# Cross attention in half batches: two key heads on two row groups of the array, and the first keys placed by a selection product

### What does this kernel compute?

```
# x (32,56,256), ctx (32,1500,256), mask (32,56,1500), all zeros here
q = (x @ Wq + bq)         # 8 key heads x 4 groups, head size 8
k = (ctx @ Wk + bk)       # 8 key heads
v = (ctx @ Wv + bv)
scores = q @ k^T / sqrt(8) + mask
out = softmax(scores) @ v
x = layernorm(out @ Wo + bo + x)
# then an RWKV layer, a latent attention with an MLP, a second RWKV layer
```

### Which lines change?

The pipeline now moves in half batches: 8 stages of 12 steps, each with two of the four pairs of key heads. One row tile belongs to one head (or half to each), with 48 array rows; the two heads of a pair lie at array rows 0 and 64, and their products alternate. The count of row units (168), exponentials (96) and value products stays; the count of row products is 288 (192 before), of score products 384 of 224 columns (192 of 448 before). The maxima are exchanged 8 times instead of 4, in two DMAs each. Each exponential has one of four probs buffers (before, halves of two). The keys of batch 0 and its queries of the first half are spread by products with a selection matrix of zeros and ones (18 products for the keys, 6 for the queries) and copied from PSUM by ScalarE and VectorE; the later ones go through memory as before. The key and value products of batch 1 move behind the first row units, the mask is loaded in two parts, and nine products on a constant tile stand at the start of TensorE. The zeroing of the queries is gone.

```diff
-EARLY_ROWS = 10
-ROWS_AT = {9: 3, 10: 4, 11: 3, 0: 4, 1: 4, 2: 3, 3: 4, 4: 4, 5: 4, 6: 4, 7: 4, 8: 1}
-OTHERS_AT = {1: [("den", -1, 0)], 2: [("turn", 1, 0), ("turn", 1, 1)], 3: [("kv", 3, 0)], 4: [("out", -1, 0)],
-             5: [("kv", 3, 1)], 8: [("kv", 3, 2)]}
+EARLY_ROWS = 6
+ROWS_AT = (2, 2, 1, 2, 2, 1, 2, 2, 1, 2, 2, 2)
+ROW_ORDER = (0, 4, 1, 5, 2, 6, 3)
 NEG_STEP = 9
...
+def others_at(s, t):
+    b = s // 2
+    if s < -1:
+        return []
+    if s % 2 == 0:
+        return {1: [("den", b - 1, 0)], 3: [("kv", b + 2, 0)], 4: [("out", b - 1, 0)], 5: [("kv", b + 2, 1)],
+                8: [("kv", b + 2, 2)]}.get(t, [])
+    first = [("kv", 1, FIRST_KV_STEPS.index(t))] if s == -1 and t in FIRST_KV_STEPS else []
+    return first + {2: [("turn", b + 1, 0), ("turn", b + 1, 1)]}.get(t, [])
...
+def row_runs(i):
+    runs = []
+    for h in range(2):
+        first = (i - 3 * h) * P
+        if not 0 <= first < QC:
+            continue
+        at, end = max(first, HALF * h), min(first + P, HALF * h + PW)
+        while at < end:
+            j = (at - HALF * h) // QW
+            room = min(end, HALF * h + (j + 1) * QW) - at
+            place = at - first
+            width = next(w for w in (128, 64, 32) if place % w == 0 and room >= w)
+            runs.append((h, j, slice(at, at + width), slice(place, place + width)))
+            at += width
+    return runs
...
+    k_scr = nc.dram_tensor("k_scr", [2, NS, KD, S], BF16).ap()
...
-        q = [sb(f"q{b}", [P, NJ, PW], BF16) for b in range(B)]
+        q = [sb(f"q{b}", [P, 2, QC], BF16) for b in range(B)]
...
-        probs = [sb(f"probs{i}", [TT, NJ // 2, 2, 2, QW]) for i in range(2)]
+        probs = [sb(f"probs{i}", [TT, 2, 2, QW]) for i in range(PROBS)]
...
+        def place_queries(pe):
+            pe.wait_ge(place_in, 32)
+            pe.wait_ge(q_lo, 1)
+            for j in range(2):
+                for r in range(3):
+                    mm = pe.matmul(ps[:, ACC, j * QW:(j + 1) * QW], place[:, 1, r, j], qp[:, r, columns(0)],
+                                   start=(r == 0), stop=(r == 2))
+            mm.then_inc(q_place_mm, 1)
+        def place_keys(pe, c):
+            pe.wait_ge(split_done, c + 1)
+            if c == 2:
+                pe.wait_ge(k_place_act, 1)
+                pe.wait_ge(k_place_dve, 1)
+            for j in range(2):
+                for r in range(3):
+                    mm = pe.matmul(ps[:, PLACE_BANKS[c][j], 0:SC], place[:, 0, r, j], k_piece[:, r, chunk(c)],
+                                   start=(r == 0), stop=(r == 2))
+            mm.then_inc(k_place_mm, 1)
...
         def early_pe(pe):
+            pe.wait_ge(ones_set, 3)
+            keep_clock(pe, ps[:, ACC, 0:QC], dense[:, 0:P], dense[:], 9)
             pe.wait_ge(loaded, 48)
             query_rows(pe, 0)
+            query_rows(pe, 1)
             pe.wait_ge(kv_loaded, 32)
-            for c in range(NKV):
-                kv_chunk(pe, 0, c, EARLY_KV[0][c])
-            pe.wait_ge(q_add, G)
-            query_rows(pe, 1)
+            kv_chunk(pe, 0, 0, FRONT[0])
+            place_queries(pe)
+            kv_chunk(pe, 0, 1, FRONT[1])
             pe.wait_ge(q_add, 2 * G)
-            for c in range(NKV):
-                kv_chunk(pe, 1, c, EARLY_KV[1][c])
+            place_keys(pe, 0)
+            place_keys(pe, 1)
+            kv_chunk(pe, 0, 2, FRONT[2])
+            pe.wait_ge(abs_done, 1)
+            pe.wait_ge(most_done, 1)
+            pe.wait_ge(q_place_act, 1)
+            pe.wait_ge(q_place_dve, 1)
+            for g in range(PAIRS):
+                mm = pe.matmul(ps[0:1, ACC, 0:1], mask_sum[:, g:g + 1], ones[:], start=(g == 0), stop=(g == PAIRS - 1))
+            mm.then_inc(flag_mm, 1)
             pe.wait_ge(kv_read, NKV)
-            pe.wait_ge(abs_done, 1)
-            pe.matmul(ps[0:1, ACC, 0:1], mask_sum[:], ones[:], start=True, stop=True).then_inc(flag_mm, 1)
             pe.wait_ge(flag_done, 1)
...
+        def key_copies(dve, c):
+            dve.wait_ge(k_place_mm, c + 1)
+            dve.tensor_scalar(ks[0][:, 1, chunk(c)], ps[:, PLACE_BANKS[c][1], 0:SC], ones_rows[:], None, ALU.add)\
+               .then_inc(k_place_dve, 1)
+        def key_casts(act, c):
+            act.wait_ge(k_place_mm, c + 1)
+            act.activation(ks[0][:, 0, chunk(c)], ps[:, PLACE_BANKS[c][0], 0:SC], ACT.Identity, bias=ones_rows[:])\
+               .then_inc(k_place_act, 1)
...
+        def pe_stage(pe, s, with_mask):
+            b, p = divmod(s, 2)
+            par = b % 2
+            def scores(t):
                 at, n = tokens(t)
-                if t == 0 and pair == 0:
-                    pe.wait_ge(neg_in, 16 * (b + 1))
-                    pe.wait_ge(k_in[NKV - 1], 32 * (b + 1))
-                    if b == 0:
-                        pe.wait_ge(ones_in, 32)
-                        pe.wait_ge(kv_read, 2 * NKV)
-                unit = UNITS * b + 2 * t + pair
+                unit = NT * s + t
+                if t == 0:
+                    pe.wait_ge(neg_in, 32 * (s + 1))
+                    if s == 0:
+                        pe.wait_ge(k_place_act, NKV)
+                        pe.wait_ge(k_place_dve, NKV)
+                    if s == 1:
+                        pe.wait_ge(ones_in, 64)
                 if unit >= 2:
                     pe.wait_ge(probs_done, unit - 1)
-                bank = 2 * (unit % 2)
-                for i in range(2):
-                    out = ps[0:n, bank + i, 0:PW]
-                    mm = pe.matmul(out, ks[par][0:MROWS, 2 * pair + i, at], q[b][0:MROWS, 2 * pair + i], start=True,
-                                   stop=not with_mask)
-                    if with_mask:
-                        mm = pe.matmul(out, mask[mask_rows(b), b // 2, at], mask_sel[mask_rows(b)], start=False, stop=True)
+                banks = [2 * (unit % 2) + h for h in range(2)]
+                if with_mask:
+                    for h in range(2):
+                        pe.matmul(ps[0:n, banks[h], 0:PW], mask[:, b // 2, at], mask_sel[:, par], start=True, stop=True,
+                                  skip_group_check=True)
+                for j in range(2):
+                    for h in range(2):
+                        first = HALF * h + j * QW
+                        mm = pe.matmul(ps[0:n, banks[h], j * QW:(j + 1) * QW],
+                                       ks[par][rows_of_head(h, MROWS), 2 * p + j, at],
+                                       q[b][rows_of_head(h, MROWS), p, first:first + QW], start=not with_mask, stop=True,
+                                       skip_group_check=with_mask)
                 mm.then_inc(score_mm, 1)
-            def values(n, t, which):
+            def values(m, t):
+                n, half = divmod(m, 2)
                 _, rows = tokens(t)
-                if t == 0:
+                unit = NT * m + t
+                if t == 0 and half == 0:
                     pe.wait_ge(vt_read, 2 * (n + 1))
                     if n > 0:
                         pe.wait_ge(acc_read, n)
-                pe.wait_ge(probs_done, UNITS * n + 2 * (t + 1))
-                for h in range(2):
-                    for j in range(NJ):
-                        lhs = vp[which][0:rows, t].rearrange("p k c -> p (k c)")[:, 64 * j + 16 * h:64 * j + 16 * h + 32]
-                        mm = pe.matmul(ps[32 * j:32 * j + 32, ACC, 0:QW], lhs, probs[t % 2][0:rows, j // 2, j % 2, h],
-                                       start=(t == 0 and h == 0), stop=(t == NT - 1), skip_group_check=True)
-                mm.then_inc(pv_mm, 2)
-            def rows(n, u, which, bank):
-                c, r = divmod(u, NR)
-                if r == 0:
-                    pe.wait_ge(k_in[c], 32 * (n + 1))
+                pe.wait_ge(probs_done, unit + 1)
+                for j in range(2):
+                    for h in range(2):
+                        c = 2 * j + h
+                        lhs = vp[n % 2][0:rows, t].rearrange("p k c -> p (k c)")[:, 64 * c + 16 * half:64 * c + 16 * half + 32]
+                        mm = pe.matmul(ps[32 * c:32 * c + 32, ACC, 0:QW], lhs, probs[unit % PROBS][0:rows, h, j],
+                                       start=(t == 0 and half == 0), stop=(t == NT - 1 and half == 1),
+                                       skip_group_check=True)
+                mm.then_inc(pv_mm, 1)
+            def rows(m, u, bank):
+                n, half = divmod(m, 2)
+                c, i = divmod(u, NR)
+                i = ROW_ORDER[i]
+                if m == 0:
                     if u == 0:
-                        pe.wait_ge(q_in[n], 32)
-                        if with_mask:
-                            pe.wait_ge(late_loaded, 16 * LATE_LOADS)
-                runs = []
-                for j in range(r * P // PW, ((r + 1) * P - 1) // PW + 1):
-                    first, last = max(r * P, j * PW), min((r + 1) * P, (j + 1) * PW)
```

(143 more changed lines are left out.)

383 lines of the change are left out of this document (193 added, 190 removed).

### Where does the old version spend its time?

One profiled execution on the slowest core, in us unless ns is written; L12 is line 12 of the kernel. 1 busy time (PEld: TensorE's weight loads), 2 busy tenths in 40 slices (PEclk: granted clock), 3 DMA queues, 4 the chain that ended last, 5 costly groups with the idle time before them and its releaser, 6 DMA issues. The chain is left out here.

```text
span 460.5 us, 7459 instructions; the slowest of 8 cores (452.7 to 460.5 us)
## 1 busy us (share of the span) xinstructions
PE 403.5 (88%) x2719; PEld 250.0 (54%) x2719; DVE 240.8 (52%) x525; ACT 191.9 (42%) x322; POOL 70.3 (15%) x99
## 2 busy tenths in 40 slices
PE   3959898999999999998789978699999959899873
PEld 2428665433343343333479946445556638699752
DVE  1328587666878778110556924355455410369541
ACT  1542003557646645878034013155545342431121
POOL 9215105002300000000101700200100010105300
PEclk9975596899999999999599979899999999999989
DMA  7958662813612100000299900210100000000000
GB/s 174 320 126 206 172 153 48 267 36 89 168 42 69 36 1 0 3 1 1 73 295 309 307 1 1 84 47 22 49 0 1 1 6 1 0 2 2 0 1 20
DMA packets 23241, 36.09 MB, mean 78 GB/s; under 512 B 6472, under 2 KB 17048, under 8 KB 22808
## 3 DMA queue, kind: packets, MB, share of 16 engines
q1 hardware_dynamic: 23198, 35.54, 27.4%
HBM read 29.91 MB, written 5.57 MB: 77 GB/s over the span
## 5 line engine op out<-in xcount | busy, mean ns | idle before, releaser
L698 DVE TENSOR_REDUCE part_max<-ps_a 128x1 f32<-128x500 f32 x168 | 104.5, 671 | 32.0 <-PE ps_a L575 30.5
L666 ACT ACTIVATE probs<-ps_a 128x896 f32<-128x896 f32 (+1 forms) x96 | 85.1, 916 | 44.0 <-PE ps_a L537 43.0
L575 PE MATMUL ps_a<-ks,q 96*128 96x500 bf16 (+1 forms) x192 | 67.6, 433 | 9.0 <-DMA ks<-k_scr 6.7
L537 PE MATMUL ps_a<-q,ks 99*128 99x448 bf16 (+1 forms) x192 | 52.6, 362 | 1.0 <-ACT probs L666 0.3
L556 PE MATMUL ps_a<-probs,vp 128*32 128x224 f32 (+1 forms) x768 | 46.3, 359 | 0.6 <-ACT probs L666 0.6
L575 PEld LDWEIGHTS ps_a<-ks,q 96*128 96x128 bf16 (+1 forms) x192 | 20.0, 123 | 39.7 <-DVE part_max L698 14.9
L2114 DVE CUSTOM_DVE_ANT_0 f_masked<-ps_c,f_mp 112x432 f32<-112x432 f32 x32 | 18.2, 605 | 29.5 <-PE ps_c L1966 29.5
L556 PEld LDWEIGHTS ps_a<-probs,vp 128*32 128x32 f32 (+1 forms) x768 | 20.0, 109 | 24.1 <-issue 16.3
L257 PE MATMUL ps_a<-ctx_t,wkv 128*128 128x500 f32 x48 | 26.3, 692 | 4.5 <-DMA ctx_t<-in_ctx_t 4.0
L120 PEld LDWEIGHTS ps_a<-wkv 128*128 128x128 f32 x104 | 27.0, 273 | 5.2 <-issue 2.7
L537 PEld LDWEIGHTS ps_a<-q,ks 99*128 99x128 bf16 (+1 forms) x192 | 16.7, 102 | 22.6 <-ACT probs L666 8.1
(11 more groups left out here) (296 smaller groups left out, 641.0 us busy)
## 6 DMA issues: line engine op xcount, KB each, us to landing
ctx_t<-in_ctx_t SPq DMA_DIRECT2D x3, 1500.0 KB, 11.1
ks<-k_scr SPq DMA_DIRECT2D x24, 187.5 KB, 3.6
kept_mlp_w<-in_mlp_w SPq DMA_DIRECT2D x2, 1024.0 KB, 8.8
k_scr<-k_piece SPq DMA_DIRECT2D x6, 281.2 KB, 4.7
ctx_t<-in_ctx_t SPq DMA_DIRECT2D x3, 500.0 KB, 7.3
mask<-in_mask SPq DMA_DIRECT2D x1, 1500.0 KB, 16.6
k_scr<-k_piece SPq DMA_DIRECT2D x8, 187.5 KB, 5.1
c_context<-in_ctx_t SPq DMA_DIRECT2D x4, 375.0 KB, 3.3
```

The lines of the kernel that those rows point to most:

```text
L537: mm = pe.matmul(out, ks[par][0:MROWS, 2 * pair + i, at], q[b][0:MROWS, 2 * pair + i], start=True, stop=not with_mask)
L575: mm = pe.matmul(out, q[n][0:SROWS, j, cols], ks[which][0:SROWS, j, chunk(c)], start=True, stop=not with_mask)
L666: act.activation(probs[t % 2][0:n, pair].rearrange("p i h n -> p i (h n)"), ps[0:n, bank:bank + 2, 0:PW], ACT.Exp).then_inc(probs_done, 1)
L698: dve.tensor_reduce(part_max[:, r, c:c + 1], ps[:, bank, 0:SC], AX_X, ALU.max).then_inc(row_read, 1)
```

### What were the times without the change?

| | |
|---|---|
| median, and the profiled execution | 468.72 us; 462.34 us |
| its span; that of the 8 cores | 460.5 us; 452.7 to 460.5 us |
| PE, DVE, ACT busy, of the span | 403.5, 240.8, 191.9 us |
| PE busy, 80 to 180 us | 97.3 of 100 us |
| PE busy, 200 to 220 us | 16.84 of 20 us |
| granted clock, 20 to 40, 40 to 60, 60 to 80 us | 0.71, 0.61, 0.82 |
| transposes of the maxima (L624), first and last of 4 | 70.1 and 185.2 us |

### Did it help?

Run time went up by 10.5%.

The changed kernel takes 514.62 us (median of 4 runs, 506.19 to 524.01) where the kernel before, on the same chip, takes 464.75 us. The ratio is 1.105, with a 95% interval of 1.082 to 1.128: slower by some 49 us, where 444 us had been forecast. Each ratio is to the kernel before on the same chip, and a gain that is given in us is the difference of two ratios times 462 us. The profiled execution took 512.79 us. In the one of 510.95 us the mean clocks are 0.851 to 0.900 by core; before they are 0.931 to 0.948.

What follows compares the result with a forecast made beforehand. TensorE held the first stage, with VectorE to become the limit: seven half batches of about 17.7 us after 53 us, then 15 units, end it near 194 instead of 217 us. Some 23 us go: 444 us, between 431 and 457.

Steps and rivals of the forecast that it cites:

- Both use half the rows of the array and run in pairs: 5 us of 19 less in each half batch.: Middle of the first stage: score and row products on half the array rows run in pairs, saving some 5 us of 19.
- Rows begin near 25 us, since the first keys no longer go through memory.: Start: first keys spread on TensorE instead of through memory, so row products begin near 25 us instead of 31.5.
- The first exponentials come near 58 us.: Start: 21 reductions of 0.7 us, with key and value products of two batches between, put first exponentials near 58, not 78.8.
- VectorE becomes the limit.: Middle: VectorE's reductions (12.9 us), maxima chain, copies, reciprocal and bubbles make about 17.7 us per half batch.
- 15 units are left at the end instead of 30.: End of first stage: 15 score units follow the last maxima instead of 30, at about 0.95 us; ends near 194 us.
- The way to the other side: Half batches: no row-group overlap, more weight loads, eight exchanges stopping TensorE; 22 us each, near 470 us; slower by over 2%: 0.05.

### Why was the prediction wrong?

The forecast was 444 us, 25 us under the 468.7 us known for the kernel before, and the change took 514.6, against 464.8 for the kernel before beside it.

**The main cause.** Two things in the change cost 38 of the 49 us (1.105 of the kernel before), and both were shown by taking them out. First, the two row groups, through the clock of TensorE. With the two key heads one below the other again in 96 rows, and what goes with that (one DMA for the maxima of a half batch instead of two), the kernel took 489.9 us, 1.064 of the kernel before: 19 us less. From the first exponentials to the last values read, the one core of the change whose clock stays up after 98 us takes 158.1 us, the seven whose clock falls 170.1 to 177.3, and with 96 rows it is 159.2 to 162.7 on all eight. So nearly all of it is the falling clock, 12 to 19 us by core; some 3 us more lie ahead of the first exponentials. Second, the place of one small transfer. With the first negated maxima sent ahead of the keys of batch 1 and of 1.5 MB of context, and all else kept, the kernel took 494.6 us, 1.075: 14 us less. With both it took 474.8 us, 38 us less, and that is 2.4% above the kernel before (interval 1.8 to 3.0).

**"Both use half the rows of the array and run in pairs: 5 us of 19 less in each half batch."** The pairing came true, the gain did not. Four score products of 224 columns, two on each row group, are busy 0.38 us where two of 448 columns on 99 rows were busy 0.54: in 12 steps, 2.0 us less (12 x 0.167, from 16.2 us by 43 units and 24.5 us by 45). The 0.35 us that was counted for a score product of the kernel before is the time from its start to its end; the products overlap, and by busy time it was 0.27 (24.5 us by 90), so there was less to save. The Trainium skill, page "TensorE: Matmul & The Clock Gate", section "The mechanism", says that products on different row groups of the array run at the same time; this trace agrees. But the row products became dearer, 0.40 us for a tile instead of 0.35, since three tiles of seven are now cut into pieces of 64 and 32 columns of weights (two of fourteen, in halves of 64, before); and the value products are now 96 blocks between others instead of 48. In the timeline of the changed kernel two whole tiles, one of each head, cost 0.38 us, and two cut ones 1.04:

```profile
181.49 1.04 PE L674 MATMUL ps_a<-ks,q 48*64 48x500 bf16 x6
...
183.18 0.38 PE L674 MATMUL ps_a<-ks,q 48*128 48x500 bf16 x2
```

At the full clock two half batches took 43.7 us with the key and value products of a batch among them and 39.3 us without, where a whole batch without them took 37.4 to 37.9 us before. The Trainium skill, page "TensorEngine Tiling (Array Packing)", section "Key Properties", says that a change of tiling mode drains the engine. The traces agree: in the middle two row products of the same width start 215 to 222 ns apart, and where the width changes, between 128 and 64 columns of weights or 64 and 32, it is 306 to 331 ns. Pairing the values of two steps took 5.5 us off their busy time in 125 us, but did not shorten the kernel (477.5 us against 474.8), so the changes of width are not a price that can be read straight off the end.

**What was not in the sum at all: the clock.** No term allowed for another clock than that of the kernel before, which is 1.00 from 84 to 212 us on all cores. In the changed kernel seven cores of eight fall to 0.50, 1.2 GHz, for 31 to 48 us in all between 166 and 244 us, although TensorE is busy 19.5 of 20 us there:

```profile
200.00:220.00 20.00, 19.50 (x138) 5.67 (x136) 11.09 (x23) 7.34 (x8) 0.00 (x0) 0.50 0.00 1
```

The core without a fall makes its last scores at 244.4 us, the last core at 257.9. With the heads in 96 rows no core fell, over all eight. A product on all 128 rows in each step kept all eight cores at 0.99 or more from 180 to 220 us, but not behind 220 us, and its own 16 us ate what it saved (515.6 us). So the lightly used array has its part in the falls, as the stacked heads show and the added products only in part. It is not enough by itself: with the same 48 rows and the maxima sent first, five cores of eight had no half clock between 90 and 229 us. What decides which core falls stays open.

**"Rows begin near 25 us, since the first keys no longer go through memory."** They began at 29.4 us instead of 31.5 (28.0 to 29.8 over the cores, 30.8 to 32.7 before). The keys no longer come by DMA, but between the last product ahead of the branch on the mask and the first row product TensorE pauses for 5.0 to 5.7 us, for nothing that the profile shows. The kernel before has 5.7 to 6.8 us there. On five of its cores the row products start within 0.2 us of the landing of the keys; on core 5 they had landed 1.8 us ahead of them, and 5.7 us passed all the same. So behind the DMA that was taken for the whole wait stood a pause nearly as long, and the selection products had 2 to 3 us to give.

**"The first exponentials come near 58 us."** They came at 82.1 us, later than before (78.8). The 21 first tiles and the products between them ended at 64 us, not 53: the clock was half from 18 to 45 us and again from 55 on, and a cut tile has three row products at 1.15 us. Then the transfer of the maxima, counted as short, stood behind others in the queue:

```profile
PE ps_a L623 <- DMA q<-neg_t: 8.8, 1, 8.8
```

It was ready at 64.9 us, issued at 72.6 and landed at 81.5. With it sent first, 8.8 us pass from the transposed maxima to the first exponentials instead of 17.3 to 18.9; the scores start 2 to 16 us earlier by core, 7 in the middle. Even then the two DMAs of the row groups take 7.6 us from issue to the first scores, where the single one of the heads in 96 rows takes 4.5.

**"VectorE becomes the limit."** It did not. From 105 to 185 us its 83 reductions take 52.0 us and it waits 11.3 us for row products; TensorE is busy for 76.6 of the 80 us.

**"15 units are left at the end instead of 30."** This was right: with the maxima of the last half batch at 242.2 us the values were read at 258.0, 16 us later, where it was 32 us before. But the work of the first layer does not shrink by it. When the first scores start, 27 tiles and the key products of two batches are done, where it was 52 tiles and three batches. What is put off at the start runs later, in the stretch that TensorE bounds. With both edits above the first exponentials come at 60 to 66 us, where it was 73 to 79, and the last values are read at 221 to 227 us, where it was 210 to 217: the stretch between takes 159 to 161 us (2 to 8 of them at half clock) instead of 137 to 138. The 2.4% left, some 11 us, are what half batches cost as they stand here; how they split between the put-off work and the doubled blocks of values was not settled.

**The way to the other side** that was named had the half batch about right and the rest wrong. It gave about 470 us for row groups that do not overlap, half batches of 22 us and doubled exchanges that stop TensorE. The half batches do take 20 to 22 us at the full clock (39.3 and 43.7 by two), but with row groups that do overlap; the exchanges stop TensorE for 6.2 us in all; the earlier start did not come, and the falls of the clock came on top.

### What carries over to other kernels?

When a product is recast to use fewer rows of the array, take the granted clock of the stretch as one of the terms. A stretch that is busy at 1.00 with 96 rows was busy at 0.50 with 48 on seven of eight cores. That cost them 12 to 19 us in the first layer, where the row groups at the full clock gave back 1 to 5.

When a stage is cut finer, follow the smallest transfer of the new first exchange through the queue that issues it: what stands ahead of it in program order waits for its own data. And put the work that the finer cut moves behind the first result on the other side of the sum; it is not saved.

### What did the runs show of the hardware that had not been expected?

- TensorE busy 19.5 of 20 us, without waits, at a granted clock of 0.50 for 31 to 48 us in all, on seven cores of both dies; with 96 rows in use instead of 48 none of it on eight cores, and with 48 rows and the first scores 7 us earlier none on five of eight.
- Two row products on different row groups of the array in 0.38 us, as one alone (0.37 or 0.38), and four score products of 224 columns in 0.36 us: the overlap itself is complete.
- 5.0 to 5.7 us between the product ahead of a branch on a register and the first product behind it, on all eight cores of the changed kernel and with nothing awaited that the profile shows; in the kernel before 5.7 us on a core whose keys had landed 1.8 us ahead of the first product.
- Row products 215 to 222 ns apart from start to start at the same width of weights, 306 to 331 ns where the width changes.
- Cores with the same program span 490.0 to 503.4 us in the profiled execution of the change (cores 2 to 7), the shortest being the one whose clock does not fall; with the heads in 96 rows it is 480.6 to 485.7 us over all eight.
